# Weight slices of the down projection: two more byte buffers in the first pass, another order of the first unit's products, one subtraction instead of two

## The edit

- Two more byte buffers (RAW) lie at 100096 and 102144; slices 0 to 21 go round five buffers, slices 22 to 43 round the first three.
- The loads of slices 8 to 11 are issued before SyncE's wait for gate's last unit.
- The order of blocks in a slice (WBLK, and the bytes on the host) is changed: products 5 and 2 now read blocks 1 and 2 of the slice, the differences of products 3 and 4 lie in blocks 0 and 3. (As before, no vector instruction overwrites the blocks of products 2 and 5.) Two 512-wide subtractions become one with 2 x 512 elements, whose destination takes every third block; the second addition doesn't need the first one's result, as before.
- In unit 0 the products 2 and 5 run first over slices 0 to 7, waiting for ScalarE alone; then the others over slices 0 to 6; then these over slice 7. Unit 8 keeps its order.
- The 16 semaphores for the loads of the output projection's weights become 8, each for two loads (line 1626 then waits for 32 in place of 16; not shown below).

```diff
@@ -146,8 +146,8 @@
 BYK = (0, 7, 8)
 SLICE_AT = [151296, 158464, 122624, 129792, 182016, 189184, 196352, 203520, 37888, 45056, 52224,
             59392, 66560, 73728, 80896, 136960, 144128, 104192, 111360, 165632, 172800, 88064]
-RAW_AT = [179968, 95232, 210688]
-WBLK = {2: 0, 5: 1, 3: 2, 4: 3, 6: 4, 7: 5, 1: 6}
+RAW_AT = [179968, 95232, 210688, 100096, 102144]
+WBLK = {3: 0, 5: 1, 2: 2, 4: 3, 6: 4, 7: 5, 1: 6}
 ZBLK = {3: 0, 4: 1, 5: 2, 2: 3, 6: 4, 7: 5, 1: 6}
@@ -200,12 +200,29 @@
+
     ms = (3, 2, 1, 5, 4, 7)
     if n == 7:
         return [(m, i - 4 * (m == 7)) for i in range(NPAIR + 4) for m in ms
                 if 0 <= i - 4 * (m == 7) < NPAIR]
-    return ([(m, k) for m in ms for k in range(HEAD[n])]
-            + [(m, k) for k in range(HEAD[n], NPAIR) for m in ms])
+    if n == 0:
+        head = ([(m, k) for m in (2, 5) for k in range(HEAD[0])]
+                + [(m, k) for m in (3, 1, 4, 7) for k in range(HEAD[0] - 1)]
+                + [(m, HEAD[0] - 1) for m in (3, 1, 4, 7)])
+    else:
+        head = [(m, k) for m in ms for k in range(HEAD[n])]
+    return (head + [(m, k) for k in range(HEAD[n], NPAIR) for m in ms])
+
+
+def raw_place(i):
+
+
+    return i % 5 if i < 22 else i % 3
+
+
+def raw_loads(i):
+
+    return sum(1 for x in range(i + 1) if raw_place(x) == raw_place(i))
 def z_before(n, m):
@@ -366,7 +383,7 @@
         f_r1, f_r2, f_c11, f_c22 = sem("f_r1"), sem("f_r2"), sem("f_c11"), sem("f_c22")
         f_g, z_rdy, zs_rdy, z_w = sem("f_g"), sem("z_rdy"), sem("zs_rdy"), sems("z_w", 2)
-        raw_ld, wd_cv, wd_rdy = sems("raw_ld", 3), sem("wd_cv"), sem("wd_rdy")
+        raw_ld, wd_cv, wd_rdy = sems("raw_ld", 5), sem("wd_cv"), sem("wd_rdy")
         sd_ld, zz_ld, z5_ld = sem("sd_ld"), sems("zz_ld", 6), sem("z5_ld")
         zt_ld, z6_ld, k6_mm = sem("zt_ld"), sems("z6_ld", 2), sem("k6_mm")
         d_mm, k_mm = sem("d_mm"), sem("k_mm")
@@ -541,16 +558,16 @@
             for m in dn_order(0)[:5]:
                 sync_zpart(e, 0, m, 0, 21, zz_ld[ZSLOT[0, m]])
             sync_zpart(e, 0, 7, 0, 11, zz_ld[ZSLOT[0, 7]])
-            for i in range(5, 8):
+            for i in range(5, 10):
                 sync_raw(e, i)
             e.wait_ge(z_w[0], 48 * NPAIR)
             for m in dn_order(0)[:5]:
                 sync_zpart(e, 0, m, 21, 22, zt_ld)
+            for i in range(10, 12):
+                sync_raw(e, i)
             e.wait_ge(f_mm, 7 * NUNIT)
-            for i in range(8, 10):
-                sync_raw(e, i)
             sync_zpart(e, 0, 7, 11, 22, z5_ld)
-            for i in range(10, 14):
+            for i in range(12, 14):
                 sync_raw(e, i)
             e.dma_start(SDB[:], sd_d[:, 0:1024].partition_broadcast(P)).then_inc(sd_ld, 16)
             for i in range(14, 22):
@@ -581,17 +598,17 @@
             if i == 0:
                 e.wait_ge(h2_mm, NST)
-            if i < 3:
+            if i < 5:
                 e.wait_ge(fw_cv, 2 * NHT)
             else:
-                e.wait_ge(wd_cv, i - 2)
+                e.wait_ge(wd_cv, 1 + max(x for x in range(i) if raw_place(x) == raw_place(i)))
             if i == 22:
                 y_stored(e, 5, 3)
                 e.wait_ge(e_st, stats_count(5, 3))
             elif i == 24:
                 y_stored(e, 5, 0)
                 e.wait_ge(e_st, stats_count(5, 0))
-            e.dma_start(RAW[i % 3][:], wd_d[i // 22, i % 22]).then_inc(raw_ld[i % 3], 16)
+            e.dma_start(RAW[raw_place(i)][:], wd_d[i // 22, i % 22]).then_inc(raw_ld[raw_place(i)], 16)
         def sync_z(e, n, m):
@@ -1037,11 +1054,10 @@
             s = SL[i % 22]
             s2 = s[:].rearrange("p (a c) -> p a c", c=512)
             e.wait_ge(wd_cv, i + 1)
-            e.tensor_tensor(s[:, 2048:3072], s[:, 0:1024], s[:, 1024:2048], ALU.add).then_inc(wd_rdy, 1)
-            e.tensor_tensor(s[:, 3072:3584], s[:, 0:512], s[:, 512:1024], ALU.add).then_inc(wd_rdy, 1)
-            e.wait_ge(wd_rdy, 4 * i + 1)
-            e.tensor_tensor(s2[:, 2], s2[:, 2], s2[:, 1], ALU.subtract).then_inc(wd_rdy, 1)
-            e.tensor_tensor(s2[:, 3], s2[:, 3], s2[:, 0], ALU.subtract).then_inc(wd_rdy, 1)
+            e.tensor_tensor(s[:, 2048:3072], s[:, 1024:2048], s[:, 0:1024], ALU.add).then_inc(wd_rdy, 1)
+            e.tensor_tensor(s[:, 3072:3584], s[:, 512:1024], s[:, 1024:1536], ALU.add).then_inc(wd_rdy, 1)
+            e.wait_ge(wd_rdy, 3 * i + 1)
+            e.tensor_tensor(s2[:, 0:4:3, :], s2[:, 0:4:3, :], s2[:, 1:3, :], ALU.subtract).then_inc(wd_rdy, 1)
         def dve_down(e):
             for i in range(8, 22):
@@ -1403,7 +1419,7 @@
         def act_dset(e, i):
             j = i % 22
-            e.wait_ge(raw_ld[i % 3], 16 * (i // 3 + 1))
+            e.wait_ge(raw_ld[raw_place(i)], 16 * raw_loads(i))
             if i == 0:
                 e.wait_ge(f_mm, 7 * (NUNIT - 4))
             elif i == 2:
@@ -1421,7 +1437,7 @@
                 e.wait_ge(d_mm, dn_mm(7, 7))
             elif i >= 22:
                 e.wait_ge(k_mm, j + 1)
-            e.add(SL[j][:, 0:2048], RAW[i % 3][:], m128_t).then_inc(wd_cv, 1)
+            e.add(SL[j][:, 0:2048], RAW[raw_place(i)][:], m128_t).then_inc(wd_cv, 1)
         def act_down(e):
             for i in range(8, 22):
@@ -1783,9 +1799,11 @@
                 pe_dprod(e, n, 6)
             top = -1
             for m, k in by_k_steps(n):
-                if k > top and n != 7:
+                if n == 0 and m in (2, 5) and k < HEAD[0]:
+                    e.wait_ge(wd_cv, k + 1)
+                elif k > top and n != 7:
                     top = k
-                    e.wait_ge(wd_rdy, 4 * (22 * (n // 8) + k + 1))
+                    e.wait_ge(wd_rdy, 3 * (22 * (n // 8) + k + 1))
                     if n == 0 and k == NPAIR - 1:
                         e.wait_ge(zt_ld, 16 * 5)
                 if k == 0:
@@ -1883,7 +1901,7 @@
     wd = (np.asarray(L0_ffn_wq_down, np.int32).T.astype(np.uint8)
           .reshape(NPAIR, 2, P, 2, 2, 512).transpose(3, 0, 2, 1, 4, 5))
     wd = np.ascontiguousarray(np.stack(
-        [wd[:, :, :, 0, 0], wd[:, :, :, 1, 1], wd[:, :, :, 0, 1], wd[:, :, :, 1, 0]],
+        [wd[:, :, :, 0, 1], wd[:, :, :, 1, 1], wd[:, :, :, 0, 0], wd[:, :, :, 1, 0]],
         axis=3)).reshape(2, NPAIR, P, 2048)
     sgv = np.ascontiguousarray(
         np.asarray(L0_ffn_s_gate, np.float32).reshape(NHT, P).T)
```

More of the change, by code:

```diff
@@ L355, in build_program @@
         tp_mm, pt_cp, at_w = sem("tp_mm"), sem("pt_cp"), sems("at_w", 2)
-        wo_ld, at_ld = sems("wo_ld", NKE), sems("at_ld", 3)
+        wo_ld, at_ld = sems("wo_ld", NKE // 2), sems("at_ld", 3)
         xo_ld, proj_mm = sems("xo_ld", 2), sem("proj_mm")
@@ L685, in pool_program @@
                     for k in range(8):
-                        e.dma_start(wout(k), woutT_d[rows(k), :]).then_inc(wo_ld[k], 16)
+                        e.dma_start(wout(k), woutT_d[rows(k), :]).then_inc(wo_ld[k // 2], 16)
             e.wait_ge(un_mm, UN[("v", 3, NST - 1)])
             for k in range(8, 12):
-                e.dma_start(wout(k), woutT_d[rows(k), :]).then_inc(wo_ld[k], 16)
+                e.dma_start(wout(k), woutT_d[rows(k), :]).then_inc(wo_ld[k // 2], 16)
             e.wait_ge(un_mm, UN[("pv", 47)])
             for k in range(12, 16):
-                e.dma_start(wout(k), woutT_d[rows(k), :]).then_inc(wo_ld[k], 16)
+                e.dma_start(wout(k), woutT_d[rows(k), :]).then_inc(wo_ld[k // 2], 16)
             for st in range(NST):
@@ L1609, in pe_out @@
                 if r == 0:
-                    e.wait_ge(wo_ld[k], 16)
+                    e.wait_ge(wo_ld[k // 2], 32)
                 ins = e.matmul(obank(r), AH[st % 3][:, k * P:(k + 1) * P],
```

## The computation

```python
attn = einsum(softmax_in_window_512(q @ k.T / sqrt(128)) @ v, w_out)
x = x + layernorm(attn(layernorm(x)))
gate = silu(qlinear(layernorm(x), wq_gate, s_gate))      # 2048 -> 5632
up   = qlinear(layernorm(x), wq_up, s_up)                # 2048 -> 5632
y    = qlinear(gate * up, wq_down, s_down)               # 5632 -> 2048
x = x + layernorm(y)
# qlinear(x, wq, s) = x @ ((wq - 128) * s[:, None]).T ; wq holds integers 0 to 255
```

## Baseline

| what | value |
|---|---|
| median of 3 runs | 2858.03 us (2852.16 to 3105.86) |
| the profiled execution's own time | 2856.17 us |
| its span, slowest core | 2854.6 us (cores: 2840.8 to 2854.6) |
| TensorE matmul busy | 2730.1 us, 96% |
| VectorE / ScalarE busy | 1567.9 us, 55% / 911.1 us, 32% |
| matmuls of down (line 1698) | 536.8 us busy, 20.6 us idle before them |
| slices made by ScalarE (line 1424) | 44, mean 1991 ns; 50.6 us idle before them |
| gate and up end, down's first matmul | 2270.3 us |

### Its profile

One profiled execution on the slowest core, in us unless ns is written; L12 is line 12 of the kernel. 1 busy time (PEld: TensorE's weight loads), 2 busy tenths in 40 slices (PEclk: granted clock), 3 DMA queues, 4 the chain that ended last, 5 costly groups with the idle time before them and its releaser, 6 DMA issues.

```text
span 2854.6 us, 41444 instructions; the slowest of 8 cores (2840.8 to 2854.6 us)
## 1 busy us (share of the span) xinstructions
PE 2730.1 (96%) x13998; PEld 1319.9 (46%) x14272; DVE 1567.9 (55%) x2734; ACT 911.1 (32%) x1413; POOL 243.7 (9%) x361
## 2 busy tenths in 40 slices
PE   5999999999999899999999999999999999999996
PEld 3555555555555444444444444444444444444442
DVE  5444444444444567776666666666666752266444
ACT  3434343343444211233333333333333520052112
POOL 0100000000000000001111111111111100001222
PEclk9999999999999999999999999999999999999998
DMA  9531132132114354322222222222222465558997
GB/s 237 118 70 32 32 56 35 30 55 38 28 29 68 120 190 174 147 53 62 62 61 61 62 62 61 57 59 62 62 62 47 150 208 184 189 155 247 286 278 231
DMA packets 108635, 301.23 MB, mean 106 GB/s; under 512 B 44816, under 2 KB 45200, under 8 KB 102288
## 3 DMA queue, kind: packets, MB, share of 16 engines
q0 software_dynamic: 38352, 140.63, 20.7%
q1 hardware_dynamic: 70080, 157.94, 18.2%
HBM read 241.48 MB, written 90.70 MB: 116 GB/s over the span
## 4 chain that ended last, share of the span: by engine, by line
PE 88%; DMA 5%; issue 3%; DVE 2%; ACT 1%; SPq 0%; POOL 0%; DVEq 0%; ACTq 0%; POOLq 0%
PE ps L1632 36%; PE ps L1532 15%; PE ps L1698 15%; PE ps L1541 7%; PE ps L1611 6%; PE ps L1591 2%; PE ps L1580 2%; DMA ZZ<-zs 2%; DMA CF<-x 1%; PE ps L1565 1%; ACT SL L1424 1%; PE ps L1568 1%; PE ps L1566 1%; PE ps L1623 1%; DMA RAW<-wd 0%
## 5 line engine op out<-in xcount | busy, mean ns | idle before, releaser
L1632 PE MATMUL ps<-AT,WS 128*128 128x512 bf16 x2758 | 633.7, 380 | 7.3 <-DVE FX L969 1.8
L1698 PE MATMUL ps<-SL,ZZ 128*128 128x512 bf16 x2415 | 536.8, 382 | 20.6 <-DVE SL L1044 9.8
L1632 PE MATMUL ps<-HD,WS 128*128 128x512 bf16 x2071 | 483.1, 380 | 5.2 <-DVE XO L881 3.0
L1532 PE MATMUL ps<-AT,WQK 128*128 128x512 bf16 x2007 | 457.2, 379 | 2.2
L1632 PEld LDWEIGHTS ps<-AT,WS 128*128 128x128 bf16 x2816 | 275.6, 98 | 338.4 <-issue 8.2
L1698 PEld LDWEIGHTS ps<-SL,ZZ 128*128 128x128 bf16 x2464 | 241.8, 98 | 315.4 <-issue 30.5
L1632 PEld LDWEIGHTS ps<-HD,WS 128*128 128x128 bf16 x2112 | 206.9, 98 | 253.4 <-issue 5.2
L828 DVE TENSOR_REDUCE STT<-ps 128x1 f32<-128x640 f32 (+4 forms) x256 | 177.7, 736 | 236.1 <-PE ps L1568 163.2
L1532 PEld LDWEIGHTS ps<-AT,WQK 128*128 128x128 bf16 x2048 | 196.6, 98 | 215.6
L848 DVE COPY PT<-ps 128x1024 bf16<-128x1024 bf16 (+2 forms) x176 | 96.3, 577 | 248.4 <-PE ps L1580 248.3
L1541 PE MATMUL ps<-WV,AT 128*128 128x512 bf16 x997 | 228.5, 381 | 1.9 <-DMA WV<-wl 0.4
(11 more groups left out here) (149 smaller groups left out, 2721.3 us busy)
## 6 DMA issues: line engine op xcount, KB each, us to landing
ZZ<-zs SPq DMA_DIRECT2D x90, 704.0 KB, 5.9
zs<-ZS POOLq DMA_DIRECT2D x44, 640.0 KB, 5.6
WR<-wgu SPq DMA_DIRECT2D x44, 512.0 KB, 3.6
CF<-x SPq DMA_DIRECT2D x16, 1024.0 KB, 12.6
WQK<-wl POOLq DMA_DIRECT2D x32, 512.0 KB, 6.0
XO<-x SPq DMA_DIRECT2D x16, 1024.0 KB, 5.1
x1s<-XO POOLq DMA_DIRECT2D x16, 1024.0 KB, 4.1
zs<-ZB POOLq DMA_DIRECT2D x88, 128.0 KB, 2.5
```

The costliest lines, as they stand in the source:

```text
L1532: ins = e.matmul(o, w[:, k * P:(k + 1) * P], h1T(k, q * 512, 512), start=(k == 0), stop=(k == NKE - 1))
L1632: ins = e.matmul(bank(u, b), wset(n, w, k), moving(p, m, k), start=(k == 0 and m not in "547"), stop=(k == 7), skip_group_check=True)
L1698: return e.matmul(dbank(n, m), ZZ[ZSLOT[n, m]][:, k * P:(k + 1) * P], SL[k][:, s:s + 512], start=start, stop=stop, skip_group_check=True)
```

## On the chip

About level: a run takes 0.31% less time than it did.

The changed kernel takes 2848.47 us (median), and against the kernel before, measured on the same chips, the ratio is 0.9969 with a 95% interval of 0.9954 to 0.9984: 8.9 us less (4.6 to 13.1, of about 2855). A second series gave 0.9970 (0.9959 to 0.9981). The median of before over its 24 runs is 2871.23 us: twelve of them took 2850 to 2858 us, the others 2884 to 3375 us, as eight of the 24 of the changed kernel took 3041 to 3390 us (the cores of one die or of both then show a lower granted clock), and the ratios leave such slow runs out.

What follows compares the result with a forecast made beforehand. The prediction took TensorE to bound the kernel, except in down's unit 0, where it waits for differences and supply. The last slice at 2300 in place of 2307.5 saves 7.5 us, with nothing given back: 2850 us, range 2843 to 2857.

Steps and rivals of the forecast that it cites:

- the sum for the new supply: Unit 0 of down: ScalarE runs 14 slices of 1.93 us from about 2270.7 to 2297.7; VectorE ends at 2299.7 to 2300.4.
- the saving in unit 0: Unit 0 of down: the last slice reaches TensorE near 2300 in place of 2307.5, 7.5 us saved.
- VectorE would then be the limit: Unit 0 of down: slice 8's differences come near 2279.5, then 13 more slices at 1.55 to 1.61 us each.
- the plain products and the step to slice 7 last: Unit 0's waits of 1.51 and 4.49 us: 44 products at about 0.22 us take TensorE to 2280, filling both.
- TensorE was paced by the supply: Unit 0, between the early waits and the last slice's 0.54 us wait: supply sets TensorE's pace; ScalarE starts slice 8 3.24 us late.
- the units behind: The sixteen units behind unit 0: order stays, nothing is given back; unit 8 gains under 0.3 us.
- The 2.59 us wait for the last product's activations: TensorE's wait of 2.59 us stays, since the activations' load hangs on the same product.
- The strongest way to the other side: Strided subtraction at half rate: VectorE takes about 2.2 us a slice, ends at 2308, delays units 0 and 8; about 2861 us.
- The change to the output projection's semaphores: Loads of the output weights: the pairs of semaphores cost about nothing.

## Review

### Why the prediction was partly right and where it missed

The main cause of the gain: unit 0 of the down stage, the first of 16, ended at the later of two paths that lay close together, and the change shortened both. Undoing one part at a time shows it. One path is TensorE's own: with the old order of products it waited 6.25 us in unit 0 (mean of the cores), mostly for the weight differences of slices 6 and 7, and ran at a lower clock behind that. The other is the supply: ScalarE finished the last slice 33.98 us after down's first matmul, since its bytes came late, and VectorE 1.8 us after. With the whole change product 3, the first product whose sum is complete, ends 30.26 in place of 36.65 us after down's first matmul, and units 0 to 7 are 6.8 us shorter. In the changed kernel with only the old order put back it ends at 36.83, and with only the old loads and three byte buffers put back at 36.67: either half of the change by itself brings next to nothing to the total (0.9992 and 1.0003 of the time before, intervals that hold 1).

Point by point:

- The step that failed is the sum for the new supply. It let ScalarE run from gate's end without a wait, 27.4 us into down, and VectorE start slice 7 as early as before, so that VectorE would end 29.4 to 30.1 us into down; the wait for the bytes of slice 5 was left as it stood in the one trace read. In the changed kernel these bytes reached ScalarE late on three of eight cores (waits of 5.6 to 6.0 us, on core 0 5.84 against 4.10 before; before, they were 1.2 to 5.1 us in one profile and 1.2 to 6.3 us in a second, so the change needn't have made them). There VectorE waited about 2 us for slice 5, started slice 7 at 7.4 to 7.8 us into down in place of 5.6 to 6.2 on these cores before, and ended at 30.6 to 31.0; product 3 ended at 31.3 to 31.7. On the other five cores VectorE ended at 28.6 to 29.5 and product 3 at 29.4 to 30.2.
- By that step the saving in unit 0 was mis-sized: 7.5 us forecast from core 0 alone, 6.1 us measured on core 0 (product 3 at 37.64 and 31.50 us) and 6.4 us on the mean of the eight cores. Core 0 of before was also the one of the eight with the latest product 3 but one (mean 36.65) and the longest stretch to unit 8 (284.36 against 280.13). A second profile of each kernel gave 37.54 and 30.46 on cores 0 to 3, 7.1 us.
- That VectorE would then be the limit, at 1.55 to 1.61 us a slice: right, 1.54 us, and without a pause to the end. TensorE's six matmuls a slice need 1.30 us, so 0.24 us a slice are still lost. With two subtractions put back for the one, a slice took 1.61 us and product 3 ended about 1.05 us later on like cores.
- That the plain products and the step to slice 7 last would fill the early waits: right, 6.25 us of idle became 0.49 (pauses of over 0.15 us).
- That between the early waits and the last slice TensorE was paced by the supply was misread: on core 0 it ran 26.93 us without a pause there, at first at the lower clock, and waited only 0.41 and 0.54 us for the last two slices. The lower clock had no term in the sum. It cost the sum little, because the change removed the early waits as well; it would have misled anyone who cost the loads alone.
- That the units behind would be neither longer nor shorter agrees with the runs so far. In one pair of profiles units 8 to 15 took 270.3 us with the change and 273.6 without, in a second pair 270.9 and 273.0. But over 7 executions of the changed kernel and 11 of before on one chip the mean span of the eight cores is 7.4 us shorter (6.0 to 8.8), and units 0 to 7 alone give 6.8 and 7.6, so most of these 2 to 3 us is scatter of single executions; an effect of 1 to 2 us there isn't excluded. The 2.59 us wait for the last product's activations was core 0's: the mean is 0.63 before and 0.59 after, so it stayed, as forecast, but small.
- The forecast of 2850 us lies close to the measured 2848.5, and in part that is luck. It took 8 us from 2858.03 us, a median of three runs; over 24 runs the median of before is 2871.23, so the plain medians lie 22.8 us apart. Side by side the kernels differ by 8.9 us (4.6 to 13.1) and 8.6 us (5.4 to 11.7), and no stage of the traces shows more.
- The strongest way to the other side, a strided destination at half rate, did not come about: 0.68 us for the 1024 elements in two blocks, 0.69 us for 1024 in a row. The Trainium skill ("VectorE: DVE Perf Modes", section "What auto-detection actually checks") lets a two-source instruction take two elements a cycle if every operand has 16 bits and step 1 between neighbours; the destination here keeps step 1 within each block of 512, and the trace agrees with that rule.
- The change to the output projection's semaphores was put at about nothing: down's first matmul starts at 2265.8 us on the mean in both kernels.

### What to carry to other kernels

Where a stage's start is fed by others while the engine that bounds it also waits in its own order, work out both ends before costing a change: the supply's last item, and the engine's path if all were ready but the early waits stayed. If they lie close, one fix gives next to nothing, and a fix that "did not help" may be half of one that does. The gap between the supplier's last instruction and the end of the first finished product tells which path ran last: 0.72 us when the supply did (old loads and buffers), 2.73 us when TensorE did (old order). Take such terms from all cores, not from the slowest that the page shows: a load that is late on some cores only, and costs nothing before, can set the end there once the rest is faster. And before a difference between two single profiles is explained, compare it with the spans of all executions.

### What was not expected of the hardware

- Waits of 1.5 and 4.5 us on TensorE cost more than their length. On core 0 of before the granted clock right behind them was 0.50, and 11 matmuls took 4 us where later 19 did, some 2.4 us lost. Over 10 us behind them it was 0.66 to 0.84 on four of the cores, and on the other four about 0.66 in the 10 us ahead of that; it was 1.00 everywhere in the changed kernel.
- Bytes issued at about the same point of the program arrive apart on different cores of one execution. In the changed kernel the loads of slices 5 to 9 were issued 20.8 us ahead of down's first matmul on core 1 and 19.7 us ahead on core 3, and ScalarE could start slice 5 at 8.3 us ahead of it on core 1, but only at 3.4 us on core 3, after a wait of 6.04 us.
- One vector instruction over two blocks in place of two instructions saves 0.07 us: 1.54 in place of 1.61 us for a slice.
